# A ten-operation inverse root on GpSimd in a four-stage transformer kernel: one third-order step and one second-order step in place of two third-order steps

**Trace summary.** How to read it: one execution, slowest core, us unless ns; L and a number is a source line. 1 busy time by engine, 2 the same in 40 slices (tenths; PEclk the granted TensorE clock), 3 DMA queues, 4 the chain that set the end, 5 groups by cost and what they waited for, 6 DMA issues and landing times.

```text
span 696.8 us, 25038 instructions; the slowest of 8 cores (693.6 to 696.8 us)
## 1 busy us (share of the span) xinstructions
PE 652.4 (94%) x10352; PEld 466.2 (67%) x10352; DVE 493.8 (71%) x1059; ACT 391.9 (56%) x704; POOL 420.2 (60%) x758
## 2 busy tenths in 40 slices
PE   7998979999999999999999999999999899998896
PEld 6776646766766676666666666667668566666575
DVE  3776667877878787878787868787753758676652
ACT  2774265646656565756565647575742545565652
POOL 6100596867687868786787767776821374845620
PEclk9999999999999999999999999999999999999999
DMA  7400511132323232433223322232230100000000
GB/s 169 138 4 2 159 42 47 41 57 71 87 78 92 81 87 80 81 91 86 78 57 103 99 66 63 77 100 76 58 91 1 46 1 2 1 1 2 1 1 16
DMA packets 35234, 42.35 MB, mean 61 GB/s; under 512 B 6409, under 2 KB 19762, under 8 KB 35122
## 3 DMA queue, kind: packets, MB, share of 16 engines
q1 hardware_dynamic: 34690, 40.69, 21.9%
q10 hardware_dynamic: 432, 0.07, 0.1%
HBM read 22.90 MB, written 0.26 MB: 33 GB/s over the span
## 4 chain that ended last, share of the span: by engine, by line
PE 71%; DVE 14%; issue 5%; POOL 4%; ACT 3%; DMA 0%; POOLq 0%; DVEq 0%; ACTq 0%
PE proj L1319 20%; PE acc L1319 13%; PE sc L1319 12%; PE ops L1319 7%; PE turn L1319 7%; PE turn L1485 5%; PE turn L1538 3%; DVE ssq L1070 2%; DVE rcs L1076 2%; DVE rcs L1077 2%; PE turn L1592 2%; DVE a_nmax L1009 2%; PE turn L1387 1%; DVE ln_st L1134 1%; POOL rcs L679 1%
## 5 line engine op out<-in xcount | busy, mean ns | idle before, releaser
L666 POOL TENSOR_TENSOR rcs<-rcs 128x512 f32<-128x512 f32 x112 | 142.4, 1277 | 69.9 <-DVE rcs L1077 69.2
L1319 PE MATMUL proj<-wqkv,hT 128*128 128x512 f32 x336 | 175.7, 612 | 8.7 <-DVE rcs L1077 6.8
L818 ACT ACTIVATE region<-proj 128x512 f32<-128x512 f32 x112 | 66.8, 596 | 105.4 <-PE proj L1319 105.1
L679 POOL TENSOR_TENSOR rcs<-rcs,inv 128x512 f32<-128x512 f32 x112 | 115.3, 1047 | 2.5
L1070 DVE TENSOR_REDUCE ssq<-region 128x8 f32<-128x512 f32 x112 | 75.7, 676 | 40.8 <-PE turn L1485 26.9
L1076 DVE TENSOR_TENSOR rcs<-proj,rots 128x512 f32<-128x512 f32 x112 | 76.2, 681 | 0.0
L1077 DVE TENSOR_TENSOR rcs<-proj,rots 128x512 f32<-128x512 f32 x112 | 76.2, 680 | 0.0
L1485 PE MATMUL turn<-ident,rcs 128*128 128x128 f32 x448 | 66.3, 278 | 7.2 <-ACT oT L765 3.4
L1319 PEld LDWEIGHTS proj<-wqkv,hT 128*128 128x128 f32 x336 | 53.7, 191 | 25.2 <-issue 10.7
L1485 PEld LDWEIGHTS turn<-ident,rcs 128*128 128x128 f32 x448 | 50.5, 143 | 28.0 <-issue 13.6
L1319 PE MATMUL sc<-kT,region 64*32 64x64 f32 (+2 forms) x3392 | 59.5, 225 | 3.4 <-issue 3.4
(11 more groups left out here) (300 smaller groups left out, 1360.7 us busy)
## 6 DMA issues: line engine op xcount, KB each, us to landing
v_win<-v_tile SPq DMA_DIRECT2D x96, 130.0 KB, 2.4
wqkv<-in_L0f_wqkv SPq DMA_DIRECT2D x36, 256.0 KB, 3.5
v_win<-v_tile SPq DMA_DIRECT2D x72, 65.0 KB, 2.1
wo<-in_L0f_wo SPq DMA_DIRECT2D x24, 128.0 KB, 4.3
w<-in_L0f_w SPq DMA_DIRECT2D x6, 341.0 KB
wqkv<-in_L1f_wqkv SPq DMA_DIRECT2D x6, 256.0 KB, 4.1
rows<-in_lb_rows SPq DMA_DIRECT2D x6, 128.0 KB, 5.7
w<-in_L0f_w SPq DMA_DIRECT2D x6, 128.0 KB
```

The lines of the kernel that those rows point to most:

```text
L666: pool.tensor_tensor(rc[k % 4], rc[k % 4], rs[k % 4], ALU.add).then_inc(c.summed, 1)
L679: pool.tensor_tensor(v, v, f, ALU.mult).then_inc(c.roped, 1)
L818: act.activation(sq[k % 2], proj[(u * c.J + j) % 2][:], ACT.Square).then_inc(c.sq_ready, 1)
L1319: return pe.matmul(o, l, r, start=start, stop=stop, skip_group_check=True)
```

**Timings so far.**

| what | value |
|---|---|
| runs of the kernel before | 699.99, 765.71 and 699.06 us (median 699.99) |
| profiled execution | 699.12 us |
| its span on the slowest core (core 6) | 696.8 us, so 2.3 us lie around the span |
| spans of the 8 cores | 693.6 to 696.8 us |
| granted TensorE clock, mean of a core | 0.994 to 0.999 |
| instructions of core 6 | 25038 |

**Task.**

```python
def l2norm(t):
    return t / jnp.maximum(jnp.linalg.norm(t, axis=-1, keepdims=True), 1e-12)
...
qkv = x @ Wqkv
q, k, v = jnp.split(qkv, 3, -1)
...
q = l2norm(q) * qs
k = l2norm(k) * ksc
...
q = q * cos * scale + rotate_half(q) * sin * scale
k = k * cos * inv + rotate_half(k) * sin * inv
out = local_attention(q, k, v)
```

**Patch.** In `rsqrt` the second step becomes one of second order, y <- y * (1.5 - 0.5 * src * y * y). The first step stays. So step `i` has one guess and ten operations behind it instead of twelve; it is called 32 times.

```diff
             def rsqrt(y, src, t, p):
 
                 link(pool.tensor_scalar(y.bitcast(I32), src.bitcast(I32), -0.5, RSQRT_SEED, ALU.mult, ALU.add))
-                for _ in range(2):
-                    link(pool.tensor_tensor(t, y, y, ALU.mult))
-                    link(pool.tensor_tensor(t, t, src, ALU.mult))
-                    link(pool.tensor_scalar(p, t, 0.375, -1.25, ALU.mult, ALU.add))
-                    link(pool.tensor_tensor(p, p, t, ALU.mult))
-                    link(pool.tensor_scalar(p, p, 1.875, None, ALU.add))
-                    link(pool.tensor_tensor(y, y, p, ALU.mult))
+
+                link(pool.tensor_tensor(t, y, y, ALU.mult))
+                link(pool.tensor_tensor(t, t, src, ALU.mult))
+                link(pool.tensor_scalar(p, t, 0.375, -1.25, ALU.mult, ALU.add))
+                link(pool.tensor_tensor(p, p, t, ALU.mult))
+                link(pool.tensor_scalar(p, p, 1.875, None, ALU.add))
+                link(pool.tensor_tensor(y, y, p, ALU.mult))
+                link(pool.tensor_tensor(t, y, y, ALU.mult))
+                link(pool.tensor_tensor(t, t, src, ALU.mult))
+                link(pool.tensor_scalar(t, t, -0.5, 1.5, ALU.mult, ALU.add))
+                link(pool.tensor_tensor(y, y, t, ALU.mult))
```

**Outcome.** New time over old: 0.9961, so close to no change.

The changed kernel takes 695.79 us (median of 7 runs, lowest 695.37) against 699.06 for the kernel before (median of 7 runs beside it). These medians count every run, also three that fell in the chip's slow state (765.71 and 783.03 us before, 718.25 after), and the ratio of 0.9961, with a 95% interval of 0.9948 to 0.9975, goes by the fast runs alone. By it the kernel takes 2.7 us less, between 1.7 and 3.6. The forecast was 2.4 us less. On the scale of 2% that is no change.

The account below looks back on a forecast made before the run. GpSimd was taken to follow VectorE mostly, setting TensorE's start alone in ten transpose groups. Gains of 0.71 and 0.71 in the first block and 1.0 in table blocks, 2.4 us, took 699.1 to 696.7; range 694.9 to 699.9.

Parts of the forecast that it names:

- What bounds the kernel: GpSimd mostly follows VectorE; it alone sets the start of ten transpose groups, five in the first block, five in table blocks.
- Price of a call: Each of 32 inverse roots loses two dependent GpSimd instructions, 0.71 us by distance of starts, 0.54 by durations.
- Place 1: First block, first call: TensorE idles 1.61 us before its first transposes, so all 0.71 us passes.
- Place 2: First block, second call: 0.62 us of TensorE idle, 0.09 more at that tile's last group; 0.71 us less in all.
- Place 3: Five blocks where GpSimd also builds the next layer's rotary tables: each loses 0.20 us of excess, 1.0 us in all.
- Places 4 to 6: Other first-stage calls (hidden by ScalarE's copy), the second attention stage, and GpSimd steps queued behind the calls: no gain.
- The rival with TensorE's gaps: Shifted work adds TensorE stops without a releaser, 1.2 us each; from three on slower, 700.3 us; chance 0.08.

Follow-up runs that it names:

- others: Short inverse root in 25 of 32 calls, old one in the first two and the five of the table tiles; ratio to the kernel before 0.9987 (0.9974 to 0.9999).
- longer_again: Kernel before with two idle small operations behind the inverse root in the 11 calls ahead of a block's first tile; ratio 1.0071 (1.0051 to 1.0090).
- first_block: Kernel before with the short inverse root in the first two of 32 calls alone; ratio to the kernel before 0.9991 (0.9978 to 1.0004).
- the late table: Kernel before, old root, with GpSimd's table step moved behind the tile's last product; ratio to the kernel before 1.0140 (1.0113 to 1.0167).
- best: Changed kernel with the table step ahead of the same layer's second-block root and 1.875 added with two constants; ratio to the kernel before 0.9963 (0.9950 to 0.9976).

**Why the prediction came out.**

- *What bounds the kernel.* Held. The count of groups that start right behind GpSimd named the places, and the runs with parts of the change confirmed each. In the changed kernel's slowest core only the five of the first block (groups 1, 4, 5, 6 and 8) still start within 0.06 us of GpSimd's end; the five of the table blocks no longer do.
- *Price of a call, 0.71 us.* Held: the distance from group 1 to 5, with one call in it, shrank by 0.70, where the durations would have given 0.54. The new form costs 0.218 us, as L654. (The 1.33 us that the working sets against the durations' 1.08 are 0.71 and 0.62; its own sum for the two calls is 1.42.)
- *Place 1, 0.71.* Measured 0.72 (idle time 1.62 to 0.90).
- *Place 2, 0.62 and 0.09 later.* This step failed in its split. The whole 0.70 passes at the fifth group and group 5 to 9 gives nothing. The idle time of 0.62 before that group was read as all that could go there; it is measured from the modelled end of the last product, and the start moved by 0.08 us more than that. That the sum is right all the same is luck: the 0.09 was added back for the last group of that tile, and the distance from group 5 to 9 stayed as it was (18.04 to 18.06 us).
- *Place 3, 1.0.* The third-to-fourth distances lost 0.82; over groups 9 to 89 without TensorE's gaps it was 1.0, as forecast. What the working missed: in some of the five the next first group would have held a part back, had its call not become shorter as well.
- *Places 4 to 6, nothing.* Held for the calls alone (others: distances and mean span as before); the blocks without a table moved by 0.02 us or less. "Nothing" is right for a saving and would be wrong for a loss, as longer_again shows.
- *The rival with TensorE's gaps.* It was priced from the cores' differences, and that was a poor source: those come in part from the granted clock. Between 100 and 500 us the changed kernel's core 2, the shortest with 689.8 us, has more of such gaps than core 0, the longest with 694.0 (core 2 in the first row):

```profile
PE sc L1323 <- issue: 4.1, 4, 1.5
...
PE sc L1323 <- issue: 3.3, 3, 1.2
```

  What core 2 lacks is a fall of the clock between group 1 and 112: from 546 to 552 us its granted clock is 1.00, that of core 0 0.54. In the kernel before, 1.8 of the 3.2 us between cores 2 and 6 are there before the first group (87.80 against 89.63); behind it core 6 has two falls of the clock and core 2 none. Between groups 9 and 89 the gaps took 3.1 us a core before and 2.9 after, 25 gaps and 27 on the eight cores, so the shift did not bring more of them. What makes them stays open.
- *The rest.* 0.72 + 0.70 + 1.0 is 2.4; the times say 2.7, with 2.4 well inside the interval. The remaining 0.3 has no place in the traces and is not more than the spans vary by: the stretch from group 97 to the end, where the forecast gives nothing, is 129.0 us before, 128.7 in the changed kernel and 128.2 in first_block, in which nothing of it was changed.

**What to carry to other kernels.**

When an engine off the average bound gets faster, look for the places where its consumer starts right behind its end (here within 0.06 us): of 32 shortened calls 7 counted, and they could be named beforehand from start and end times. Some of the others were needed all the same, so that the next place did not hold back what the 7 gave. A wait named for an engine is no gain if another engine ends within a tenth of a microsecond; check the second one's distance to the start in a neighbouring block. The same places have no margin to the other side, and a step moved away from its consumer's path may stand in that of the next consumer (the late table took 0.8 us off the five distances, and the kernel came out 9 us longer). Before two spans are compared to a microsecond, compare the granted clock of their cores in the same stretches.

**What the runs showed of the hardware.**

GpSimd's `tensor_scalar` on 128x32 float32 took 0.29 us with one constant (an addition or a maximum) and 0.22 us with two (a product and an addition), in place or not (L656 in the kernel before and in best, L654). In a chain in which each operation waits for the one before, a 128x32 operation costs 0.07 to 0.09 us more than its span (0.08 and 0.09 in the earlier trace rows, 0.07 behind L656 in best). Where TensorE's granted clock fell to 1.2 GHz once between groups 97 and 112, that distance was 1.1 us longer (100.9 against 99.8), and it fell on some cores and not on others that ran the same program in the same execution.
